# Score matmuls of the third layer: each head's data in one half of the array's rows, keys without zero padding

### What does this kernel compute?

```python
xn = _layernorm(x, axis=-1)
x = x + _L2_attn_ref(xn, ...) + _L2_ffn_ref(xn, ...)

def _L2_attn_ref(x, Wq, bq, Wk, bk, Wv, bv, Wo, bo):
    B, S, D = x.shape                      # 4, 512, 128
    H, Hd = (16, 8)
    def proj(W, b):
        y = jnp.einsum('bsd,ed->bse', x, W) + b
        return y.reshape(B, S, H, Hd).transpose(0, 2, 1, 3)
    Q, K, V = proj(Wq, bq), proj(Wk, bk), proj(Wv, bv)
    scores = jnp.einsum('bhqd,bhkd->bhqk', Q, K) / np.sqrt(Hd)
    attn = jax.nn.softmax(scores, axis=-1)
    out = jnp.einsum('bhqk,bhkd->bhqd', attn, V)
    out = out.transpose(0, 2, 1, 3).reshape(B, S, D)
    return jnp.einsum('bsd,ed->bse', out, Wo) + bo
```

### What was edited?

Heads are paired as even and odd neighbours. The even head's 48 stack rows are in partitions 0 to 47 with its maxima in 48 to 50; the odd head's are in 64 to 111 with maxima in 112 to 114. A score matmul reads only its own head's rows: 48 (mx) or 51 (ex) in place of 96 or 102. Key stacks have no zeros and are half as wide, and GpSimd's clearing of them is gone. Query stacks, maxima and the rows of ones are loaded by two DMAs in place of one, for the same or a smaller sum of bytes. Within a group of four heads, mx steps now go over the heads inside the token block, so that successive mx steps alternate between even and odd heads, as ex steps did already by head number. The weights' rows are permuted on the host to suit. The MERGE list is the same.

```diff
                   (wide0[:, 0:2048], arena[:, 12288:14336])],
-              2: [(w0[:, 0:2048], arena[:, 14336:18432]), (wide0[:, 0:2048], arena[:, 10240:14336]), (wA[:, 0:2048], arena[:, 0:4096])]}
+              2: [(w0[:, 0:2048], arena[:, 14336:16384]), (wide0[:, 0:2048], arena[:, 10240:12288]), (wA[:, 0:2048], arena[:, 0:2048])]}
         HD = {1: 4, 2: 8}
         HJ = {1: 4, 2: 2}
         HG = {1: 32, 2: 16}
-        HR = {1: 108, 2: 102}
         CAUSAL = {1: True, 2: False}
...
         def kof(lay, h):
-            return h % 8 // 4 * 4 + h // 8 if lay == 1 else h
-
-        def quad(n):
-            return (0, 2, 1, 3)[n]
+            return h % 8 // 4 * 4 + h // 8 if lay == 1 else h // 2
+
+        def qof(lay, h):
+            return h % 8 if lay == 1 else h // 2
+
+        def rows_of(lay, h, with_max):
+            if lay == 1:
+                return slice(0, 108 if with_max else 96)
+            return slice(64 * (h % 2), 64 * (h % 2) + (51 if with_max else 48))
 
         def tile_of(lay, n):
             if lay == 1:
                 hf, r = n // 4, n % 4
                 return [(8 * j + 4 * hf + r, 2 * j + hf) for j in range(4)]
-            return [(4 * quad(n) + j, 4 * quad(n) + j) for j in range(4)]
+            return [(4 * n + j, 4 * n + j) for j in range(4)]
 
         def tops_of(lay):
             if lay == 2:
-                return [((4 * quad(n) + j, t, 0),) for n in range(4) for j in range(4) for t in range(4)]
+                return [((4 * n + j, t, 0),) for n in range(4) for t in range(4) for j in range(4)]
             todo = []
...
         def place(lay, h):
+            if lay == 2:
+                return 8 * (h // 8) + 4 * (h % 2) + h % 8 // 2
             return HG[lay] // 2 * (h % 8 // 4) + 4 * (h // 8) + h % 4
...
         rot_u3 = signals("stack_gpsimd", 1)
-        kz_done = signals("keys_cleared", 1)
         mx_mm, mxT_tr = signals("maxima_tensor", 2)
...
                     k = (t + 1) * P if CAUSAL[lay] else T
-                    m = mm(bank[:, o:o + k], HQ[lay][i][0:96, h % 8, t * P:(t + 1) * P], HK[lay][i][0:96, kof(lay, h), 0:k],
+                    r = rows_of(lay, h, False)
+                    m = mm(bank[:, o:o + k], HQ[lay][i][r, qof(lay, h), t * P:(t + 1) * P], HK[lay][i][r, kof(lay, h), 0:k],
                            True, not CAUSAL[lay])
...
                 q0_, bank, causal = kb * P if CAUSAL[lay] else 0, scoreb(*u), CAUSAL[lay]
-                m = mm(bank[:, 0:T - q0_], HK[lay][i][0:HR[lay], kof(lay, g), kb * P:(kb + 1) * P],
-                       HQ[lay][i][0:HR[lay], g % 8, q0_:T], True, not causal)
+                r = rows_of(lay, g, True)
+                m = mm(bank[:, 0:T - q0_], HK[lay][i][r, kof(lay, g), kb * P:(kb + 1) * P],
+                       HQ[lay][i][r, qof(lay, g), q0_:T], True, not causal)
                 if causal:
...
                             dv.wait_ge(*w)
-                    dst = ytok(lay, b).rearrange("p t (n j i) -> p t n j i", n=4, i=8)[:, :, quad(n), :, :]
+                    dst = ytok(lay, b).rearrange("p t (n j i) -> p t n j i", n=4, i=8)[:, :, n, :, :]
                 dv.wait_ge(*vstep.now())
...
 
-            def clr(lay, b):
-                if lay == 2:
-                    po.wait_ge(*(pv_mm.at(1, b + 1, 31) if b else wo_mm.at(3, 1)))
-                    po.memset(HK[2][b].rearrange("p g c -> p (g c)").bitcast(F32), 0.0).then_inc(*kz_done.up(b))
-
             def rot(b, n):
...
 
-            return dict(nrm1=nrm1, qk2=qk2, mxT=mxT, xt=xt, cmb=cmb, ln2=ln2, bp=bp, bv=bv, ks0=ks0, clr=clr, rot=rot)
+            return dict(nrm1=nrm1, qk2=qk2, mxT=mxT, xt=xt, cmb=cmb, ln2=ln2, bp=bp, bv=bv, ks0=ks0, rot=rot)
...
                 else:
-                    sy.wait_ge(*kz_done.at(b))
-                sy.dma_start(HK[lay][i][96:HR[lay], :, :], d[f"kone{lay}"].bitcast(BF16)).then_inc(*kone_in[i].up(lay))
+                    sy.wait_ge(*(pv_mm.at(1, (3, 1, 3)[b], 31) if b else wo_mm.at(3, 1)))
+                for r in ((96,) if lay == 1 else (48, 112)):
+                    src = d[f"kone{lay}"].bitcast(BF16)
+                    sy.dma_start(HK[lay][i][r:r + src.shape[0], :, :], src).then_inc(*kone_in[i].up(lay))
...
                 if lay == 2:
-                    sy.wait_ge(*kz_done.at(i))
                     if i == 0:
...
                 sy.wait_ge(*part_q[b].at(lay, nj - 1, 2))
-                sy.dma_start(HQ[lay][i][0:96], qd.rearrange("(r g) c -> r g c", g=8)).then_inc(*stack_in[b].up(lay, "q"))
-                sy.wait_ge(*part_k[b].at(lay, nj - 1, 2))
                 w = 96 // nj
                 for j in range(nj):
-                    sy.dma_start(HK[lay][i][w * j:w * j + w, 8 * j:8 * j + 8, :],
+                    sy.dma_start(HQ[lay][i][64 * j:64 * j + w], qd[8 * w * j:8 * w * j + 8 * w, :].rearrange("(r g) c -> r g c", g=8)) \
+                        .then_inc(*stack_in[b].up(lay, "q", j))
+                sy.wait_ge(*part_k[b].at(lay, nj - 1, 2))
+                for j in range(nj):
+                    sy.dma_start(HK[lay][i][64 * j:64 * j + w],
                                  kd[8 * w * j:8 * w * j + 8 * w, :].rearrange("(r g) c -> r g c", g=8)).then_inc(*stack_in[b].up(lay, "k", j))
...
                 sy.wait_ge(*part_m[b].at(lay, hf))
-                sy.dma_start(HQ[lay][i][96:HR[lay], 4 * hf:4 * hf + 4, :], dr.rearrange("s (j g) c -> (s j) g c", g=4)) \
-                    .then_inc(*max_in[hf][b].up(lay))
+                if lay == 1:
+                    sy.dma_start(HQ[lay][i][96:108, 4 * hf:4 * hf + 4, :], dr.rearrange("s (j g) c -> (s j) g c", g=4)) \
+                        .then_inc(*max_in[hf][b].up(lay))
+                else:
+                    for j in range(2):
+                        sy.dma_start(HQ[lay][i][64 * j + 48:64 * j + 51, 4 * hf:4 * hf + 4, :], dr[:, 4 * j:4 * j + 4, :]) \
+                            .then_inc(*max_in[hf][b].up(lay))
...
     c["kone1"] = bf(one.reshape(12, 8, T))
-    one = np.zeros((3, 2, 16, T), np.float32)
-    for h in range(16):
-        one[:, h // 8, h] = 1
-    c["kone2"] = bf(one.reshape(6, 16, T))
+    c["kone2"] = bf(np.ones((3, 8, T)))
     c["hsel"] = (i[:, None] // 8 == np.arange(16)[None]).astype(np.float32)
...
 
-    o2 = np.arange(P).reshape(2, 8, 8).transpose(0, 2, 1).reshape(P)
+    o2 = np.arange(P).reshape(8, 2, 8).transpose(1, 2, 0).reshape(P)
     put("bq2", np.asarray(x["L2_attn_bq"])[o2])
```

### What did one profiled run look like?

How to read it: one execution, slowest core, us unless ns; L and a number is a source line. 1 busy time by engine, 2 the same in 40 slices (tenths; PEclk the granted TensorE clock), 3 DMA queues, 4 the chain that set the end, 5 groups by cost and what they waited for, 6 DMA issues and landing times.

```text
span 1303.2 us, 23823 instructions
## 1 busy us (share of the span) xinstructions
PE 1186.4 (91%) x9238; PEld 699.7 (54%) x9238; DVE 901.2 (69%) x1863; ACT 695.5 (53%) x1678; POOL 339.4 (26%) x349
## 2 busy tenths in 40 slices
PE   7967987789888787999999999988999999999998
PEld 4534565657555563566666776744443322334665
DVE  4689754344676678867766777766578887888476
ACT  3455356765854530555555445454666666656621
POOL 1242370000272205822101131065322431111000
PEclk9977888988999885999999999999999999999999
DMA  7200114441110300442433346321404413001000
GB/s 235 61 1 1 59 48 122 119 125 50 39 39 16 97 4 33 132 143 69 123 114 93 110 132 196 108 60 29 104 2 99 102 23 79 3 2 31 1 9 25
DMA packets 71468, 92.41 MB, mean 71 GB/s; under 512 B 9846, under 2 KB 55670, under 8 KB 69766
## 3 DMA queue, kind: packets, MB, share of 16 engines
q1 hardware_dynamic: 67260, 82.50, 22.1%
q0 software_dynamic: 4096, 8.40, 2.1%
HBM read 62.10 MB, written 28.77 MB: 70 GB/s over the span
## 4 chain that ended last, share of the span: by engine, by line
PE 75%; DVE 11%; ACT 5%; POOL 5%; issue 3%; DMA 1%; SPq 0%; DVEq 0%; ACTq 0%
PE psB L428 37%; PE psA L428 30%; PE psB L432 5%; POOL slots_x L1934 2%; DVE mx L1462 2%; PE psA L432 2%; POOL tH L1947 2%; ACT pbuf L1795 1%; ACT pbuf L1709 1%; DVE st L1170 1%; DVE arena L1090 1%; DVE pbuf L1183 1%; DMA wA<-slots_x 1%; ACT L1709 0%; DVE st L1173 0%
## 5 line engine op out<-in xcount | busy, mean ns | idle before, releaser
L1795 ACT ACTIVATE pbuf<-psA 128x512 f32<-128x512 f32 (+3 forms) x768 | 351.3, 489 | 217.8 <-PE psA L428 211.2
L1462 DVE TENSOR_REDUCE mx<-psA 128x1 f32<-128x512 f32 (+3 forms) x520 | 326.1, 660 | 76.7 <-PE psA L428 74.0
L428 PE MATMUL psA<-arena 64*64 64x128 f32 (+6 forms) x1504 | 154.5, 298 | 4.0 <-DVE mx L1462 1.8
L1709 ACT ACTIVATE pbuf<-psA,st,rq 128x128 f32<-128x128 f32 x256 | 113.7, 459 | 68.2 <-DVE st L1173 67.7
L428 PE MATMUL psB<-pbuf,arena 128*64 128x128 f32 (+4 forms) x1536 | 132.0, 390 | 12.8 <-ACT pbuf L1721 12.2
L428 PEld LDWEIGHTS psA<-arena 64*64 64x64 f32 (+3 forms) x1504 | 85.1, 141 | 62.8 <-ACT pbuf L1795 33.4
L428 PE MATMUL psA<-arena,w 96*128 96x512 bf16 (+4 forms) x320 | 110.7, 403 | 1.3 <-ACT pbuf L1721 1.0
L428 PE MATMUL psA<-w_mdiagT,w_identb 128*128 128x128 bf16 x512 | 108.7, 220 | 0.0
L1851 POOL CAST arena<-tF 16x512 bf16<-16x512 f32 (+2 forms) x24 | 14.6, 607 | 318.1 <-DVE tF L1471 245.7
L428 PE MATMUL psB<-xf,wA 128*128 128x128 f32 x624 | 92.2, 292 | 0.0
L428 PEld LDWEIGHTS psB<-xf,wA 128*128 128x128 f32 x624 | 81.1, 202 | 6.1 <-issue 2.0
(11 more groups left out here) (317 smaller groups left out, 2255.2 us busy)
## 6 DMA issues: line engine op xcount, KB each, us to landing
wA<-in_moe SPq DMA_DIRECT2D x39, 576.0 KB, 3.7
wA<-in_moe SPq DMA_DIRECT2D x39, 256.0 KB, 2.9
slots_x<-wA SPq DMA_DIRECT2D x20, 256.0 KB, 3.7
slots_y<-tH SPq DMA_DIRECT2D x18, 256.0 KB, 3.6
wA<-slots_x SPq DMA_DIRECT2D x15, 256.0 KB, 3.8
arena<-stack1k SPq DMA_DIRECT2D x4, 768.0 KB, 6.9
arena<-stack2k SPq DMA_DIRECT2D x8, 384.0 KB, 7.0
stack1q<-arena SPq DMA_DIRECT2D x4, 384.0 KB, 3.6
```

What stands on the lines that cost most here:

```text
L428: return pe.matmul(out, lhsT, rhs, start=start, stop=stop, skip_group_check=True)
L1462: dv.tensor_reduce(m[:, t, h:h + c], maxb(lay, b, n)("mx", lay, b, n)[:, 0:c * k].rearrange("p (c k) -> p c k", c=c), AX.X, ALU.max) \
L1709: a = ac.activation(sm[:, k, :], S[:, P * k:P * k + P], ACT.Exp, bias=st[:, 4 + k:5 + k], scale=rq(b)[:, 4 * h + k, kv, x:x + 1], accum_ou ...
L1795: ac.activation(pb(lay, b, s, j)[:, 0:T - q0_], scoreb("ex", lay, b, s, j)[:, 0:T - q0_], ACT.Exp, bias=0.0, scale=1.0) \
```

### What were the times without the change?

| | |
|---|---|
| median of 3 runs | 1303.21 us (1300.84 to 1306.26) |
| profiled execution, own time | 1304.98 us |
| span of its profile | 1303.2 us |
| granted TensorE clock, mean | 0.949 |
| PE busy | 1186.4 us (91%) |
| DVE busy | 901.2 us (69%) |
| ACT busy | 695.5 us (53%) |
| POOL busy | 339.4 us (26%) |
| DMA queue q1 | 22.1% of 16 engines' span |

### What did the forecast say?

TensorE was taken to set the pace from 1000 to about 1195 us, with VectorE's idle time capping the gain at 34 us. Taking 60%, 20 us, plus perhaps 1 us later, it predicted 1283 us, range 1269 to 1299 us.

### Faster or slower?

Run time went up by 1.7%.

The changed kernel takes 1328.07 us (median of 10 runs, 1318.01 to 1334.71) against 1305.08 us (10 runs, 1300.84 to 1310.40) for the kernel before. The ratio is 1.0166, 95% interval 1.0128 to 1.0204. The forecast was 1283 us.

What follows compares the result with a forecast made beforehand.

Steps and rivals of the forecast that it cites:

- TensorE sets the pace in the third layer's attention: From 1000 to about 1195 us, the chain of waits is 48% matmuls into psA, mostly scores, and 39% psB.
- score matmuls on different halves of the rows overlap: In the third layer, matmuls on different row halves run together; four on separate array parts took 0.41 us, hardly more than one.
- The rival that was named: Score matmuls do not overlap or bank waits separate them, and longer maxima loads delay ex steps: 1306 us; no separate chance given.
- Where the change acts: Placed from 1000 to about 1195 us, with perhaps 1 us more from the ex steps alone after 1195 us.
- The size of the gain, 20 us: From 1000 to about 1195 us: 60% of the 34 us ceiling, as two banks per stream and fixed order leave bubbles.
- half of 108 us of streaming hidden: 512 third-layer score matmuls at 0.21 us stream 108 us; hiding about half would give back some 45 us of TensorE time.
- a ceiling of VectorE's idle time: VectorE idles 10.5 us of 60 there, so the 195 us can shrink by 34 us at most.
- the extra small loads and the missing clear cost and give nothing: GpSimd's clearing is off the path and gives nothing; the extra small DMAs cost nothing that shows.
- 1303 less 20 and 1 us: Forecast sum: 20 us gained from 1000 to about 1195 us, perhaps 1 us after; the prediction gave 1283 us.
- a microsecond for each of four sequences: In the rival, waiting for two loads of maxima delays ex steps by a microsecond per sequence, giving 1306 us.

### Why was the prediction wrong?

- **That TensorE sets the pace in the third layer's attention** was right: matmuls made up about 93% of the chain of waits there before the change.
- **That score matmuls on different halves of the rows overlap** was right: two of them start in the same 0.01 us at 1085.27 us of the changed kernel's span. The rival that was named, that they do not overlap, is out; bank waits, its other half, are there. With all scores put into one half, and nothing else altered but that odd heads read their even neighbour's data, the kernel took 1387.84 us against 1328.07 us with the overlap. The Trainium skill, TensorE: Matmul & The Clock Gate, Part 3, says that such matmuls run concurrently; this trace agrees: 111 of the 326 score-to-score neighbours start within 10 ns of each other.
- **Where the change acts** was placed from 1000 us on. The trace of before has third-layer maxima scores from 935 us on, between the second layer's full-row matmuls, and the forecast has no term for that stretch:

```profile
935.21 0.59 PE L428 MATMUL psA<-arena,w 96*128 96x512 bf16 x2
```

- **The size of the gain, 20 us** from half of 108 us of streaming hidden and then a ceiling of VectorE's idle time, did not come. The 108 us took all 512 scores as hideable, but only 329 of them are followed by another score. Between these neighbours TensorE gave back 24.2 us (81.9 to 57.7 us of start-to-start time), not 45. The stretch in which third-layer scores run beside each other shrank only from 193.7 to 190.0 us: of the 18.9 us given back there, 9.8 went at the about 96 places beside full-row matmuls, 3.5 at those beside value products and 2.0 between other matmuls. VectorE was not the ceiling: with the maxima's reductions halved the stretch was still 187.4 us. Waits for the two banks of each stream kept pairs apart: for the maxima 1.8 to 6.6% of the chain, for the exponentials 2.1 to 5.8%.
- **The step that failed by being left out: the price of a neighbour on other rows.** The sum counted only score-to-score neighbours. It put the cost of all others at nothing. Every time a half-row score stands beside a full-row matmul, 0.09 to 0.10 us of weight load shows: score to transpose 0.22 to 0.32 us, transpose to score 0.11 to 0.21 us. There are about 230 such places in the whole layer, and their time rose from 45.2 to 70.1 us, by 24.9 us, about what the overlap gave back. Some of this rise is the slower clock; at 0.1 us each the places alone make 23 us, as an estimate. While the first sequence's maxima scores run between the second layer's full-row matmuls there are 94 of them (15.5 to 25.1 us), and this stretch grew from 96.9 to 104.3 us. The kernel before with 64 in place of 96 rows in those 64 matmuls, and its own loads and order, took 105.0 us there, with the clock never below full speed. The trace of before had a like price in view, where a value product (pv) of 9 columns came 0.31 us after a score and not 0.22.
- **The other step left out: the granted clock.** The sum had no term for it, as if it stayed at 1.00. In the changed kernel it was 0.84, 0.73 and 0.91 in the 20 us pieces from 1220 us on, where the last sequence's exponent scores run between the fourth layer's many short matmuls:

```profile
1220.00:1240.00 20.00, 20.00 (x121) 12.14 (x121) 6.08 (x25) 11.38 (x22) 0.00 (x0) 0.84 0.00 1
1240.00:1260.00 20.00, 20.00 (x95) 10.20 (x96) 9.99 (x32) 6.30 (x12) 0.00 (x0) 0.73 0.00 1
1260.00:1280.00 20.00, 19.51 (x101) 13.18 (x99) 13.69 (x33) 4.86 (x8) 1.01 (x1) 0.91 0.04 14
```

  The part of the span from the last maxima's store to the end grew by 14.0 us, from 100.7 to 114.8 us, with 20.5 us of it at half clock; as an estimate, these cost at most half of themselves, 10 us. The ten timed runs, from 1318 us at a mean clock of 0.946 to 1335 us at 0.926, spread with the clock too.
- **That the extra small loads and the missing clear cost and give nothing** fits in the first stretch: with the loads, the clear and the order of before, and only the rows altered, its loss was all there. For the later stretches no run took them apart.
- **Two sums** are slightly off: 1303 less 20 and 1 us is 1282 us and not 1283, and a microsecond for each of four sequences gives 1307 us and not 1306. Neither bears on the miss.

The main cause of the slowdown is the interleaving of half-row and full-row matmuls. It costs directly: in the traces the places beside full-row matmuls took 24.9 us more, the slower clock included, while the overlap gave back 24.2 us, and the kernel before with only 64 maxima scores of one sequence on 64 rows lost 8.1 us in their stretch. And the clock falls with it: the kernel before with the last sequence's 64 exponent scores on 64 rows took 1333.96 us against 1305.01 us with 96 rows. With a discarded matmul of 16 columns on 64 rows ahead of each of these scores, all real work unchanged, it took 1328.57 us, ratio 1.0194 (1.0125 to 1.0263), with the clock at 0.50 from 1220 to 1240 us, where it is 1.00 in the kernel before. How much of the clock's fall in the changed kernel is due to the changes of rows and how much to half-row work without a partner stays open: with all scores in one half of the rows 102.7 us were at half clock in place of 30.7 us. And what 64 more short matmuls on all rows would do to the clock was not measured.

### What carries over to other kernels?

Packing small matmuls into parts of the array paid here only where they stood together in TensorE's queue: count the neighbours of another tile shape, at the start-to-start price that the trace shows, before counting the overlap. A fixed order made for full-row matmuls puts the halves between transposes, value products and the next layer's work; an order that keeps them together was not tried. And look where a stream begins and ends beside other layers' work, not only at its dense middle. In such a stretch of many short matmuls, small idle times can also cost through the clock: with 64 rows in the last 64 exponent scores the end of the span grew by 23.6 us, and 37.5 us of it were at half clock.

### What did the runs show of the hardware that I had not expected?

- A matmul of 16 columns on 64 rows ahead of each of the last 64 exponent scores brought the granted clock from 1.00 to 0.50 for 24 us, though no real work was altered. Before it fell, matmuls started about 0.1 us later than before at the changes of rows, while its busy share on the page stayed at 20.00 of 20.00 us: the busy share did not show it.
- The same half-row scores came with far more time at half clock without overlap (102.7 us from 915 us on, to the end) than with it (30.7 us from 909 us on).
- A weight load that ran under the matmul ahead while both used all rows came later once one of them used half: at full clock the next matmul started 0.09 to 0.10 us later, the same for a 16-column matmul on 64 rows as for one of 512 columns.
